# Recurrence fed from memory on the core, its first products spread over its steps, and unread products at its seam and in the last part

### Which function is being tuned?

```python
# layer 2, after its attention:
U = (layernorm(x) @ W_in.T + b_in) @ Bmat            # "drive": 64 values for each token
def step(s, u_t):
    s = silu(s @ A.T) + u_t
    return s, s
states = scan(step, zeros, U)                        # 256 steps, all 16 sequences at once
x = x + states @ Cmat + (program_probs.mean(axis=1) @ W_prog.T + b_prog)
# layer 3, 16 heads of 16:
attn = softmax(q(x) @ k(ctx).T / 4, over the queries)
y = x + (attn @ v(ctx)) @ Wfc + bfc
out = layernorm(y) * gamma + beta
```

### Which lines change?

Six things. (1) The last sequence's drives are written by ScalarE straight into `S`; those of the other fifteen are loaded from HBM at the end of the first part, once they are stored. (2) Program probabilities are loaded into a free place after the second attention of the last sequence, and their mean is spread by VectorE at the end of its list in the first part; GpSimd zeroes `G` there too. (3) The first part no longer ends with a wait for the last stores. (4) Two chunks of dense products come before the first step, in halves of 256 columns; ten halves follow behind steps 1 to 10, beside their unread product. (5) Twelve unread 128-column products stand behind the last drive, and the third part issues those that the planner lists for it. (6) The third part's first three residual loads move into the second part, and `ctx3` moves by 1536 columns to make room.

```diff
+        def keep_busy(eng, banks, bank, last, count):
+            if last and banks.release(last):
+                eng.wait_ge(*banks.release(last))
+            for _ in range(count):
+                eng.matmul(psum[:, bank, 0:P], cw[:, 0:P], cw[:, 0:P], start=True, stop=True)
...
             # first part, SyncE, behind its list
+                eng.wait_ge(*banks.at(("y", A2.name, BATCH - 1)))
+                eng.dma_start(ctx_probs, t["probsT"]).then_inc(probs_in, 16)
+                for p in range(BATCH - 1 - STREAMS, BATCH - 1):
+                    eng.wait_ge(*u_stored[p % STREAMS].at(p))
+                eng.dma_start(S[0:STATE, 0:BATCH - 1, :], t["drive"].rearrange("s p k t -> k (s p) t")[:, 0:BATCH - 1, :]).then_inc(drive_in, 16)
             # GpSimd, behind its list
+                eng.wait_ge(*banks.at(("y", "geglu", BATCH - 1)))
+                eng.memset(G[:, :, :], 0.0).then_inc(zeroed, 1)
             # TensorE, behind its list
+                keep_busy(eng, banks, bank, last, 12)
             # VectorE, behind its list
+                eng.wait_ge(probs_in, 16)
+                eng.reduce_sum(pm[STATE:P, :], ctx_probs, X).then_inc(mean_step, 1)
+                eng.wait_ge(mean_step, 1)
+                eng.tensor_scalar(pm[STATE:P, :], pm[STATE:P, :], 1.0 / CTX, None, ALU.mult).then_inc(mean_step, 1)
+                eng.wait_ge(mean_step, 2)
+                eng.tensor_copy(S[STATE:P, :, :], bcast(pm[STATE:P, :].unsqueeze(2), [STATE, BATCH, TOKENS])).then_inc(mean_step, 1)
             # ScalarE
+                    dst = S[0:STATE, p, :] if p == BATCH - 1 else uT(p)
...
-                for p in range(BATCH - STREAMS, BATCH):
-                    eng.wait_ge(*r_stored[p % STREAMS].at(p))
-                    eng.wait_ge(*u_stored[p % STREAMS].at(p))
             # second part, SyncE
-                eng.dma_start(probs, t["probsT"]).then_inc(probs_in, 16)
-                eng.dma_start(S[0:STATE, :, :], t["drive"].rearrange("s p k t -> k (s p) t")).then_inc(drive_in, 16)
...
+                for p in range(BATCH - STREAMS, BATCH):
+                    eng.wait_ge(*r_stored[p % STREAMS].at(p))
+                for b in range(LATE):
+                    eng.dma_start(res_in[b], by_round(t["res"])[b]).then_inc(*r3_loaded[b].next(b))
             # TensorE
-                for c in range(last):
-                    preload(c)
+                def preload(c, half):
+                    first = c * CHUNK + half * CHUNK // 2
+                    eng.matmul(psum[:, c, half * TOKENS:(half + 1) * TOKENS], a_pad[:, :],
+                               S[:, :, first:first + CHUNK // 2].rearrange("p b t -> p t b"), start=(half == 0), stop=(half == 1)).then_inc(au_done, 1)
+                for c in range(2):
+                    preload(c, 0)
+                    preload(c, 1)
...
                 for n in range(1, TOKENS - 1):
                     if n == CHUNK + 1:
-                        preload(last)
+                        preload(last, 0)
+                        preload(last, 1)
                     step(n)
+                    if n < 2 * last - 3:
+                        preload(*divmod(n + 3, 2))
+                        idle(last)
+                        continue
             # third part, TensorE
                 for kind, a, n, b in ORDER3["tensor"]:
+                    if ("tensor", kind, a, n, b) in PLAN3.idle:
+                        keep_busy(eng, banks3, *PLAN3.idle["tensor", kind, a, n, b])
                     steps[kind](a, n, b)
```

More of the change, by code:

```diff
@@ L696, in build @@
         passed = ctx.enter_context(nc.semaphore("passed"))
+        drive_in = ctx.enter_context(nc.semaphore("drive_in"))
+        probs_in = ctx.enter_context(nc.semaphore("probs_in"))
+        mean_step = ctx.enter_context(nc.semaphore("mean_step"))
+        zeroed = ctx.enter_context(nc.semaphore("zeroed"))
+        ctx_probs = free0[STATE:P, 0:BATCH * CTX].rearrange("p (b c) -> p b c", b=BATCH)
         banks = Banks(nc, ctx, "", counts, psum, signals, PLAN)
@@ L1150, in _ @@
                          "out": out, "hidden": hidden, "down": down, "drive": drive}
[L1151 to L1156, removed]
                 for kind, a, n, p in ORDER["tensor"]:
                     if ("tensor", kind, a, n, p) in PLAN.idle:
-                        keep_busy(*PLAN.idle["tensor", kind, a, n, p])
+                        keep_busy(eng, banks, *PLAN.idle["tensor", kind, a, n, p])
                     steps[kind](a, n, p)
+                bank = next(b for b in range(8) if b not in PLAN.banks["u", BATCH - 1])
+                last = [key for t in ORDER["tensor"] for key, _, _ in PLAN.fills["tensor", *t] if bank in PLAN.banks[key]][-1]
+                keep_busy(eng, banks, bank, last, 12)
             @block.vector
@@ L1623, in drive @@
                     eng.wait_ge(*banks.at(key))
-                    eng.activation(uT(p), banks.tile(key)[0:STATE, 0:TOKENS], ACT.Identity, bias=bb[:, 0:1]) \
+                    dst = S[0:STATE, p, :] if p == BATCH - 1 else uT(p)
+                    eng.activation(dst, banks.tile(key)[0:STATE, 0:TOKENS], ACT.Identity, bias=bb[:, 0:1]) \
                         .then_inc(*banks.released(key, uT_ready, p))
@@ L1628, in store @@
                     eng.wait_ge(*uT_ready.at(p))
-                    eng.dma_start(drive_all[p], uT(p)).then_inc(*u_stored[p % STREAMS].next(p))
+                    if p < BATCH - 1:
+                        eng.dma_start(drive_all[p], uT(p)).then_inc(*u_stored[p % STREAMS].next(p))
                     eng.wait_ge(*bias_added.at(("lnu", p)))
@@ L1642, in _ @@
                     steps[kind](a, n, p)
-                for p in range(BATCH - STREAMS, BATCH):
-                    eng.wait_ge(*r_stored[p % STREAMS].at(p))
-                    eng.wait_ge(*u_stored[p % STREAMS].at(p))
-        drive_in = ctx.enter_context(nc.semaphore("drive_in"))
-        probs_in = ctx.enter_context(nc.semaphore("probs_in"))
         late_in = ctx.enter_context(nc.semaphore("late_in"))
-        zeroed = ctx.enter_context(nc.semaphore("zeroed"))
         blank = ctx.enter_context(nc.semaphore("blank"))
-        mean_step = ctx.enter_context(nc.semaphore("mean_step"))
-        probs_spread = ctx.enter_context(nc.semaphore("probs_spread"))
         au_done = ctx.enter_context(nc.semaphore("au_done"))
@@ L1660, in build @@
         z = psum[:, :, :].rearrange("p a (t b) -> p (a t) b", b=BATCH)
-        probs = work_[0][STATE:P, 0:BATCH * CTX].rearrange("p (b c) -> p b c", b=BATCH)
         CHUNK = 512 // BATCH
@@ L1681, in build @@
         beside = spare[:, 9728:9984]
-        ctx3 = [spare[:, n * KT * CTX:(n + 1) * KT * CTX].rearrange("p (k c) -> p k c", k=KT) for n in range(BATCH)]
+        ctx3 = [spare[:, 1536 + n * KT * CTX:1536 + (n + 1) * KT * CTX].rearrange("p (k c) -> p k c", k=KT) for n in range(BATCH)]
         kx3 = [w[2][:, n * 308:(n + 1) * 308] for n in range(6)]
@@ L1697, in qT3, with by_round @@
             return x_res[b % LATE]
+        r3_loaded = [sig(f"r3_loaded{p}", 16) for p in range(LATE)]
+        def by_round(a):
+            return a.rearrange("s b p t d -> (s b) p t d")
         def heads3(u):
@@ L1720, in _ @@
                     eng.memset(vs[p], 0.0).then_inc(blank, 1)
-                eng.wait_ge(blank, LATE)
-                eng.memset(G[STATE:P, :, :], 0.0).then_inc(zeroed, 1)
             @block.vector
             def _(eng):
[L1726 to L1733, removed]
                 for b in range(BATCH):
@@ L1744, in _ @@
                 eng.wait_ge(drive_in, 16)
-                eng.wait_ge(probs_spread, 1)
+                eng.wait_ge(mean_step, 3)
+                eng.wait_ge(zeroed, 1)
                 last = TOKENS // CHUNK - 1
-                def preload(c):
-                    eng.matmul(psum[:, c, :], a_pad[:, :], S[:, :, c * CHUNK:(c + 1) * CHUNK].rearrange("p b t -> p t b"),
-                               start=True, stop=True).then_inc(au_done, 1)
-                for c in range(last):
-                    preload(c)
-                eng.wait_ge(zeroed, 2)
+                def preload(c, half):
[5 more added lines that the diff above has]
+                    preload(c, 1)
                 def step(n):
@@ L1794, in _ @@
             def _(eng):
-                eng.wait_ge(au_done, 1)
+                eng.wait_ge(au_done, 2)
                 def step(n):
@@ L1807, in build @@
         banks3 = Banks(nc, ctx, "late_", counts, psum, signals, PLAN3)
-        r3_loaded = [sig(f"r3_loaded{p}", 16) for p in range(LATE)]
         stored = [sig(f"stored{p}", 16) for p in range(LATE)]
@@ L1815, in build @@
         moments3, rstd3, yhat_ready, out_step = sig("moments3"), sig("rstd3"), sig("yhat_ready"), sig("out_step")
-        def by_round(a):
-            return a.rearrange("s b p t d -> (s b) p t d")
         with nc.Block() as block:
@@ L1822, in _ @@
                 res_all = by_round(t["res"])
-                for b in range(BATCH):
```

(4 more changed lines are left out.)

### What did one profiled run look like?

How to read it: one execution, slowest core, us unless ns; L and a number is a source line. 1 busy time by engine, 2 the same in 40 slices (tenths; PEclk the granted TensorE clock), 3 DMA queues, 4 the chain that set the end, 5 groups by cost and what they waited for, 6 DMA issues and landing times. The chain is left out here.

```text
span 2756.1 us, 49674 instructions
## 1 busy us (share of the span) xinstructions
PE 2553.0 (93%) x18872; PEld 1932.0 (70%) x18872; DVE 1791.0 (65%) x4143; ACT 1349.3 (49%) x3518; POOL 758.0 (28%) x841
## 2 busy tenths in 40 slices
PE   5899999999999999999999999999999979998886
PEld 4686777777777778777777777777767665665553
DVE  3985576877777777877777878787764430116765
ACT  2644354656464646555565646564543312225554
POOL 3551132323232323323232324232320010003322
PEclk9998999999999999999999999999999999997877
DMA  5320021112121111111111212121110020001100
GB/s 205 59 52 19 1 41 27 33 28 38 27 35 28 36 28 32 27 32 31 28 35 28 39 28 36 26 35 25 28 32 1 6 59 6 1 1 50 35 20 20
DMA packets 222427, 90.78 MB, mean 33 GB/s; under 512 B 205281, under 2 KB 212785, under 8 KB 221425
## 3 DMA queue, kind: packets, MB, share of 16 engines
q1 hardware_dynamic: 215728, 67.68, 12.5%
q10 hardware_dynamic: 6464, 19.93, 1.9%
HBM read 27.80 MB, written 9.44 MB: 14 GB/s over the span
## 5 line engine op out<-in xcount | busy, mean ns | idle before, releaser
L1122 PE MATMUL psum<-hT,w_l 128*128 128x256 f32 x2048 | 469.6, 383 | 1.9 <-ACT hT L1458 1.9
L1122 PEld LDWEIGHTS psum<-hT,w_l 128*128 128x128 f32 x2048 | 380.6, 190 | 68.3 <-issue 13.6
L1598 ACT ACTIVATE work<-psum 128x1024 f32<-128x1024 f32 (+1 forms) x224 | 220.1, 1021 | 253.8 <-PE psum L1052 127.7
L842 POOL TENSOR_TENSOR rstd<-ms,half 128x2 f32<-128x2 f32 (+1 forms) x144 | 102.5, 712 | 714.3 <-DVE ms L1215 587.5
L1582 ACT ACTIVATE work<-psum,nbias,qs 128x256 f32<-128x256 f32 x512 | 281.4, 570 | 30.8 <-DVE nbias L1294 30.4
L1156 PE MATMUL psum<-w_l 128*128 128x128 f32 x1668 | 247.9, 287 | 3.9 <-ACT bqs L1442 3.7
L1156 PEld LDWEIGHTS psum<-w_l 128*128 128x128 f32 x1668 | 216.0, 194 | 35.3 <-issue 25.7
L882 POOL TENSOR_SCALAR work<-work 128x1024 f32<-128x1024 f32 x128 | 134.3, 1049 | 371.4 <-DVE work L1388 356.6
L1291 DVE TENSOR_REDUCE nmax<-psum 128x4 f32<-128x1024 f32 (+1 forms) x192 | 206.4, 1075 | 43.2 <-PE psum L1002 43.2
L947 PE MATMUL psum<-hT,w_l 128*128 128x256 f32 x896 | 215.8, 386 | 14.6 <-ACT hT L1458 14.4
L1134 PE MATMUL psum<-w_l,work 128*128 128x256 f32 x1024 | 227.8, 381 | 1.4 <-DVE work L1419 1.4
(11 more groups left out here) (195 smaller groups left out, 4756.2 us busy)
## 6 DMA issues: line engine op xcount, KB each, us to landing
w_l<-in_w_l ACTq DMA_DIRECT2D x1, 5120.0 KB, 25.6
x_res<-in_x SPq DMA_DIRECT2D x16, 256.0 KB, 2.7
res<-x_res ACTq DMA_DIRECT2D x16, 256.0 KB, 2.3
w_l<-res SPq DMA_DIRECT2D x16, 256.0 KB, 2.7
out<-work ACTq DMA_DIRECT2D x16, 256.0 KB, 2.0
w_l<-in_w_l ACTq DMA_DIRECT2D x1, 3072.0 KB, 13.9
work<-work SPq DMA_TRANSPOSE x192, 3.1
w_l<-in_w_l SPq DMA_DIRECT2D x2, 1024.0 KB, 8.4
```

The lines of the kernel that those rows point to most:

```text
L1122: mm = eng.matmul(banks.tile(key)[:, h * TOKENS:(h + 1) * TOKENS], w1[:, k, h, m * P:(m + 1) * P], hT[p][:, k, :], start=(k == 0), stop=(k ...
L1598: eng.activation(pt(n, p)[0:a.kp, :], banks.pair(key)[0:a.kp, :, :].rearrange("p r n -> p (r n)"), ACT.Exp) \
```

### What were the times without the change?

| what | number |
| --- | --- |
| time, median of 3 (lowest to highest) | 2770.53 us (2768.13 to 2771.28) |
| the profiled execution's own time, and its span | 2757.79 us, 2756.1 us |
| busy share: TensorE, VectorE, ScalarE, GpSimd | 93%, 65%, 49%, 28% |
| granted TensorE clock, mean | 0.968 of full |
| first part, barrier and second part's start | to about 2259 us |
| steps of the recurrence (255 activations at line 1798) | 2270.4 to 2479.9 us |
| one step in steady state (line 1758, start to start) | 0.77 us |
| third part | 2480.5 us to the end |
| 128x256 product at line 1122, mean of 2048, nearly all at full clock | 383 ns |

### What did the forecast say?

The prediction saw two stretches that matter: the seam, where nothing computes during a data round trip, and the third part, at a clock of 0.78. Sum: 2770.5 - 17 - 20 = 2733 us, range 2712 to 2754.

### Faster or slower?

New time over old: 0.9875, so faster.

The changed kernel takes 2731.72 us (median of 4, 2722.5 to 2736.0) against 2769.99 us (median of 4, 2768.13 to 2771.28). The ratio of the two is put at 0.9875, with a 95% interval of 0.9842 to 0.9908: 1.25% faster, or 35 us (25 to 44), where the two medians differ by 38.3 us. Fifteen later executions of the kernel before lay between 2751.16 and 2773.29 us, with a median of 2762.63, so a median of four can be several us off. The traced execution of the changed kernel has a span of 2728.6 us.

The account below looks back on a forecast made before the run.

Parts of the forecast that it names:

- the seam: Between first part and first step: removing the drives' round trip gains 20 us, 3 us given back behind steps, net 17 us.
- unread products in the third part: Third part, 275 us: clock rises from 0.78 to about 0.95, gaining 20 us, under half of 48 us.
- The half products: Dense products at 0.43 us per half: four before the first step, more behind steps 1 to 10, giving back 3 us.
- The clock at the seam: Before the first step: unread products keep the clock up, with the first step at about 2260.5.
- The early residual loads: The third part's residual loads issued earlier: worth under 1 us.
- The strongest rival: Third part grows some 20 us, unread products blocking ready work, clock hardly rising: about 2775 us; slower by over 0.2%: 0.04.

### Why was the prediction right?

The forecast was 2733 us, from 2770.5; measured were 2731.72 against 2769.99 us, ratio 0.9875 (0.9842 to 0.9908). Direction and size are right: the forecast gains 37 us, the ratio gives 35 us and the two medians 38 us. Inside the sum, the seam and the steps gave less than forecast and the third part more.

**The main cause: unread products in the third part keep TensorE's clock up.** Put alone into the kernel before, they gave a ratio of 0.9921 (0.9891 to 0.9951), about 22 of the 35 us that the whole ratio stands for; the rest of the change without them gave 0.9954 (0.9932 to 0.9975), about 13 us. With them the granted clock in that part is 0.99 instead of 0.78, its 128x256 product takes 398 instead of 530 ns, and the part takes 251.9 instead of 276.4 us (270.0 us when they alone are taken out of the changed kernel): 18 to 25 us by the traces. The forecast took 20 us for it. It reckoned that the work would need 0.78 x 219.75 = 171 us of TensorE at full clock, 48 us less, and counted under half of that; 236 - 65 = 171 us is indeed what the work takes now. That only half arrives has the reasons that the forecast gave. The unread products stand in the way: with half of them left in, the clock was still 0.97 and the part took 243.4 us, 8.5 us less. And VectorE has its share: with that half, TensorE waited 7.4 us for it before the last products of the attention, where it had waited 1.9 us.

**The seam: the round trip of the drives to HBM and back is gone, as forecast, but it gave 16.6 us instead of 20.** The stretch from the last transpose to the first step went from 28.1 to 11.5 us. The forecast had GpSimd end last, at its zeroing, and VectorE's mean 0.5 us ahead of it, each by its own row. It left out that the two run side by side: VectorE's multiply went from 0.47 to 3.33 us, ending when GpSimd's zeroing ended, and VectorE held the barrier, which opened about 2 us later than forecast. With the zeroing moved ahead by more than 20 us the multiply took 0.17 us. The 0.47 us before were themselves a wait, which the rows before could show: that multiply ended at 2265.29, the zeroing beside it at 2265.27. The other part of the miss is the next point.

**The half products: the step of the forecast that failed.** It priced one at 0.43 us, half of the 0.86 us at which the records of the dense products follow each other. But each product is two records: the row that it named, 6.37 us for x7, is cut off at the end of its window, and the whole list is fourteen records in 12.39 us, for seven products. So 0.86 us is half a product of 512 columns, which is the price of one whole half product. The seven took 12.3 us from 2268.32 to 2280.64, 1.76 us each, as the starts in the rows before showed. So four halves ahead cost 3.6 us and not 1.7, and the ten behind steps 1 to 10 cost 8.7 us and not 3: the steps' stretch went from 199.0 to 207.7 us. With all of them ahead again the stretch from the last transpose to the last step took the same 219.2 us, so spreading them over the steps gained nothing. Net, the seam and the steps gave 7.9 us in the traces where 17 were forecast. The version without the third part's unread products gives 12.7 us (7 to 19) by its ratio to the kernel before, and 8.0 us by the medians of the same series, 2754.67 against 2762.63 us.

**The clock at the seam was to be kept up by the twelve unread products: it was not, and it did not matter.** With them it fell to 0.66 in one window of 5 us, without them to 0.50; the stretch from the last transpose to the last step took 219.2 and 219.3 us.

**The early residual loads, under 1 us:** right. With the unread products in, the third part took 251.9 us with the early loads and 251.6 us without them.

**The sum.** Forecast 17 + 20 = 37 us. The traces give 7.9 + 24.5 = 32.4 us, less a first part that ended 4.9 us later, which is well within its spread between executions. The ratio gives 35 us, and the two versions that have one half of the change each give 12.7 and 21.8 us by theirs. So the seam's term was about 9 us too large by the traces and the third part's up to 4.5 us too small, and the two misses partly cancel. That the forecast of 2733 us came within 2 us of the median is luck: executions of one kernel differ by more than that (2722.5 to 2736.0 us for the changed one).

**The strongest rival,** that the unread products stand before ready work and the clock hardly rises, is half true: they do stand there (with half of them the part is 8.5 us shorter), but the clock rose.

### What carries over to other kernels?

Where a stretch that is bound by products is granted a clock well under 1 though TensorE looks busy (here 0.78 at 80% busy), unread products in its gaps can pay: here they did even at a quarter of TensorE's busy time. Then halve their number and look at the clock again, since the surplus is on the chain. Before moving products into the gaps of a chain of small steps, count records per product and check that the gap is as long as the product: here a half product of 0.86 us was put into a step of 0.77 us that an unread product already filled. Two engines that are cheap by their own rows may not be cheap side by side: look whether an instruction of VectorE ends just when a long write of GpSimd does, and put such a write where VectorE is not on the path.

### What did the runs show of the hardware?

The dense products read their moving operand with a step of 256 elements from one column to the next. One record of 256 columns took 0.43 to 0.46 us whatever the clock. With G zeroed early, eight of them took from 2269.96 to 2273.57, 3.61 us, at full clock:

```profile
2270.00:2275.00 5.00, 5.00 (x14) 2.37 (x14) 0.00 (x0) 1.44 (x3) 1.87 (x3) 1.00 0.81 283
```

Without the seam's unread products eight of them took from 2276.26 to 2279.97, 3.71 us, at a clock of 0.50. Traffic on the DMA engines is not what sets this pace: in the kernel before, where a record of 512 columns starts every 0.86 us, it held in this window too, with next to no traffic:

```profile
2275.00:2280.00 5.00, 5.00 (x7) 1.03 (x5) 0.00 (x0) 0.00 (x0) 0.00 (x0) 1.00 0.01 2
```

Eight records with contiguous columns go at the clock's pace, as two rows of the chain of waits show, of the changed kernel and of the one with half of the third part's unread products, and the window of each:

```profile
2507.46 1.99 PE psum L1950 x8
```

```profile
2507.00:2510.00 3.00, 2.92 (x22) 2.04 (x26) 0.51 (x1) 2.98 (x14) 0.00 (x0) 1.00 0.00 0
```

```profile
2638.19 3.71 PE psum L1950 x8
```

```profile
2638.00:2642.00 4.00, 4.00 (x11) 3.17 (x10) 1.28 (x2) 2.45 (x11) 0.00 (x0) 0.50 0.02 4
```

That is 1.99 us at a clock of 1.00 and 3.71 us at half of it. So the wide step costs 1.6 us for eight records at full clock and nothing at half. With it the read of the operand, not TensorE's clock, seems to set the pace; no run changed the step alone. The Trainium skill, "SBUF — State Buffer", in its note on cachelines, says that accesses within a 16-byte line run at full bandwidth and each that crosses to a new line pays. By that rule every column of these products pays, and the trace agrees in kind: 3.61 us against 1.99 us for eight records at full clock. That the clock then no longer matters is what these runs add.
